# Row-maxima transfers of a four-layer attention chain begun by ScalarE instead of SyncE

## The edit

The two transfers of each MT leave SyncE's list. ScalarE begins them behind its own copy, after it has waited for the copy's semaphore. Sizes, addresses and semaphores of the transfers are the same.

```diff
@@ SyncE
-                    elif st.kind == "MT":
-                        wait_result(sp, w, "MT", s, a)
-                        for j in range(2):
-                            at = 64 * j + PENALTY_ROW
-                            sp.dma_start(q_st[s][at:at + 2, :, :].bitcast(F32),
-                                         neg_max_t[s][H * j:H * j + H, :].bitcast(F32)).then_inc(m_dma[s].sem, 16)
                     elif st.kind == "OUT":
@@ ScalarE
                     elif kind == "MT":
                         wait_misc_full(act, w, u)
                         nc.scalar.copy(neg_max_t[s], misc[b][0:2 * H, 0, :]).then_inc(misc_free[b].sem, 1)
+                        wait_result(act, w, "MT", s, a)
+                        for j in range(2):
+                            at = 64 * j + PENALTY_ROW
+                            nc.scalar.dma_start(q_st[s][at:at + 2, :, :].bitcast(F32),
+                                                neg_max_t[s][H * j:H * j + H, :].bitcast(F32)).then_inc(m_dma[s].sem, 16)
```

## What the kernel has to compute

```python
Q, K, V = q_in @ wq + bq, k_in @ wk + bk, k_in @ wv + bv      # 16 heads of 16 features
scores = einsum('bqhd,bkhd->bhqk', Q, K) / scale
scores = where(mask, scores, -inf)
attn = softmax(scores, axis=-1)                                # exp(score - row maximum) / row sum
out = einsum('bhqk,bhkd->bqhd', attn, V) @ wo + bo
# then residual sums, layer norms, and in L1 and in the last layer a feed-forward of width 1024
```

## Baseline

| | before |
|---|---|
| median of 3 runs | 6961.5 us |
| profiled execution | 6962.87 us, span 6961.1 us |
| TensorE matmul busy | 6265.3 us, 90% |
| VectorE busy | 3476.9 us, 50% |
| ScalarE busy | 2974.0 us, 43% |
| chain that ended last | PE 65%, DVE 10%, ACT 7%, issue 7%, DMA 4%, SPq 3% |

### One profiled run, no edit

The page is one execution under the profiler, slowest core; times in us unless marked ns, Lnnn a source line. Parts: engine busy times, 40 slices in busy tenths (PEclk is TensorE's granted clock), DMA queues, the critical chain, the costliest instruction groups (busy, mean ns, idle before and its releaser), DMA issues.

```text
span 6961.1 us, 114083 instructions
## 1 busy us (share of the span) xinstructions
PE 6265.3 (90%) x41950; PEld 4100.9 (59%) x41950; DVE 3476.9 (50%) x7306; ACT 2974.0 (43%) x6465; POOL 216.3 (3%) x464
## 2 busy tenths in 40 slices
PE   7898998989989898998989989899898998989988
PEld 4655665556655656656556565565655656556555
DVE  4454545545455454554545545455454554545544
ACT  3344443444444344443435434354343443434433
POOL 0000000000000000000000000000000000000000
PEclk9999999999999999999999999999999999999999
DMA  1332223323132222222232233222332223322133
GB/s 66 54 44 46 47 40 54 41 46 49 38 53 42 46 49 47 48 38 51 47 53 39 38 55 50 49 40 34 55 53 46 44 29 67 44 46 45 30 65 41
DMA packets 292280, 325.42 MB, mean 47 GB/s; under 512 B 43312, under 2 KB 282736, under 8 KB 283504
## 3 DMA queue, kind: packets, MB, share of 16 engines
q1 hardware_dynamic: 291696, 317.53, 27.5%
HBM read 102.42 MB, written 8.39 MB: 16 GB/s over the span
## 4 chain that ended last, share of the span: by engine, by line
PE 65%; DVE 10%; ACT 7%; issue 7%; DMA 4%; SPq 3%; POOL 1%; DVEq 0%; ACTq 0%; POOLq 0%
PE misc L693 28%; PE acc L719 6%; DVE neg_max L1122 4%; PE wide L783 4%; PE wide L806 3%; PE acc L754 3%; PE misc L852 3%; PE misc L701 3%; PE wide L738 2%; ACT probs L962 2%; PE misc L829 2%; PE misc L878 2%; PE misc L888 2%; SPq L581 2%; DMA q_st<-inner 2%
## 5 line engine op out<-in xcount | busy, mean ns | idle before, releaser
L1122 DVE TENSOR_REDUCE neg_max<-wide 128x4 f32<-128x1024 f32 x1024 | 1217.4, 1221 | 471.3 <-PE wide L806 468.1
L953 ACT ACTIVATE probs<-wide 128x1024 f32<-128x1024 f32 x768 | 785.8, 1028 | 398.8 <-PE wide L783 308.6
L806 PE MATMUL wide<-k_wide,q_st 63*128 63x256 f32 x4096 | 483.9, 328 | 215.3 <-DMA k_wide<-inner 126.5
L719 PE MATMUL acc<-probs,v 128*32 128x256 f32 x8192 | 612.9, 390 | 29.0 <-ACT probs L953 23.7
L806 PEld LDWEIGHTS wide<-k_wide,q_st 63*128 63x128 f32 x4096 | 305.4, 191 | 539.8 <-issue 361.0
L962 ACT ACTIVATE probs<-wide,top 128x256 f32<-128x256 f32 x1024 | 471.9, 478 | 218.9 <-DVE top L1138 204.1
L813 PE MATMUL misc<-pen,ident_b 128*128 128x512 bf16 x1752 | 495.1, 398 | 40.6 <-issue 28.6
L783 PE MATMUL wide<-q_st,k_wide 64*128 64x256 f32 x4096 | 491.8, 325 | 43.8 <-ACT probs L953 14.6
L783 PEld LDWEIGHTS wide<-q_st,k_wide 64*128 64x128 f32 x4096 | 300.5, 185 | 367.1 <-issue 260.1
L693 PE MATMUL misc<-x_t,wf 128*128 128x256 f32 x2048 | 474.7, 384 | 3.6 <-issue 1.7
L1138 DVE TENSOR_REDUCE top<-wide 128x2 f32<-128x512 f32 x512 | 329.3, 685 | 286.7 <-PE wide L738 286.7
(11 more groups left out here) (120 smaller groups left out, 8941.5 us busy)
## 6 DMA issues: line engine op xcount, KB each, us to landing
q_st<-inner SPq DMA_DIRECT2D x768, 128.0 KB
k_wide<-inner SPq DMA_DIRECT2D x768, 128.0 KB
wf<-in_w1f SPq DMA_DIRECT2D x16, 1024.0 KB, 5.0
wg<-in_w1g SPq DMA_DIRECT2D x16, 1024.0 KB, 7.4
wf<-in_w5f SPq DMA_DIRECT2D x16, 1024.0 KB, 4.8
wg<-in_w5g SPq DMA_DIRECT2D x16, 1024.0 KB, 6.9
c_t<-in_ctx_t SPq DMA_DIRECT2D x32, 256.0 KB, 2.9
x_t<-in_x_t SPq DMA_DIRECT2D x32, 256.0 KB, 3.9
```

What stands on the lines that cost most here:

```text
L719: ins = mm(acc[r:r + SLOT, 0:S], v16[s][:, kt, h:h + SLOT], probs[d][:, j, pp, :], start=kt == 0, stop=kt == QT - 1, skip_group_check=True)
L806: ins = mm(wide[d][:, j, qt, :], q_st[s][rr, n, qt * P:qt * P + P], k_wide[s][rr, n, :], start=a != SA and qt == 0, stop=True, skip_group_ ...
L953: ins = fn(probs[d][:, :, :, :], wide[d][:, :, :, :], ACT.Exp, scale=SCALE[a])
L1122: v.tensor_reduce(neg_max[s][:, :, PAIRS + n::H].rearrange("p t j -> p j t"), wide[d][:, :, :, :], AX_X, ALU.max, negate=True).then_inc(wi ...
```

## Timing with the edit

New time over old: 1.0122, so slower.

The changed kernel took 7048.04 us (median of 4 runs, 7028.9 to 7068.83 us) against 6960.73 us before; the ratio is 1.0122, with a 95% interval of 1.011 to 1.0134. It is slower by 87 us. The four runs differ more than runs of the kernel before, and they go with TensorE's mean granted clock: 7028.9 us at 0.978, 7040.36 at 0.976, 7055.72 at 0.973, 7068.83 at 0.971 (before: 0.982). The profiled one is the run of 7055.72 us.

A forecast was written before the change was run, and what follows sets the result against it. TensorE was taken as busy for 90% of the span, with no single engine setting every step. A hold of 33 to 42 us less a gain of 4 to 10 us gave about 29 us slower: 6990 us, range 6950 to 7040 us.

The forecast's parts named there:

- What the change could remove: TensorE's waits for the MT transfers, 39.1 us, mostly issue and flight that stay; a tenth to a quarter saved, 4 to 10 us.
- The cost of an issue: On ScalarE behind each MT copy: 654 ns per issue as on SyncE, 1.3 us per MT, 167 us in all.
- The share of the hold that reaches the end: Of ScalarE's 167 us behind the MT copies, a fifth to a quarter delays the end, 33 to 42 us; the rest is absorbed.
- the sum: Whole kernel: 33 to 42 us of ScalarE hold less 4 to 10 us of gain, about 29 us slower.
- The opposite case: ScalarE absorbs every hold; separate queue and relieved SyncE halve the 39.1 us: about 6942 us; chance of over 0.2% faster 0.15.

## Afterwards

### Why the prediction was wrong

**Main cause.** The two issues, 621 ns each, hold ScalarE for about 1.4 us behind its copy of the maxima. Behind two of the eight such copies of a turn (stream 1 in the attention SA, stream 0 in CA) TensorE is about to need what ScalarE does next. With ScalarE beginning only those two pairs of transfers the kernel took 7041.79 us, 1.0111 times the kernel before; with only the other six, 1.0022 times; the whole change is 1.0122. The gaps that this opens cost twice: 2.46 us a turn as plain stall, 39 us in all, and about 54 us because TensorE is longer at a granted clock of 1.2 GHz (382.6 us, 249.9 before). Half of the extra time lies right behind these gaps, where the clock of the kernel before stayed at 2.4 GHz; most of the rest lies at the joints of the turns, where it fell before too.

**What the change could remove was small: right, and smaller yet than forecast.** The prediction said that SyncE already stood waiting at every copy, and hoped for 4 to 10 us of the 39.1 us that TensorE waited for the transfers. These waits went from 39.1 to 37.3 us, 1.8 us less. The Trainium skill, in "DMA: Bandwidth & Descriptors", section "Issuing engines are not separate DMA queues", says that starting transfers from several engines at once saves only the time to initiate them, "which is usually small relative to the DMA itself". This trace agrees that little else is saved. Small the issues were not: two took 1.27 us on an engine whose next instruction was wanted, where one of these transfers took 2.31 us in the chain of the kernel before.

**The cost of an issue: right.** The 654 ns that an issue took on SyncE were carried over to ScalarE; there it took 621 ns.

**The share of the hold that reaches the end: right in sum by luck, wrong in shape.** The estimate was that a fifth to a quarter of the 167 us of hold reaches the end, 33 to 42 us; the stall alone is 39 us. The share was a guess from ScalarE's busy time, and the stall isn't spread: 0.78 and 1.35 us behind two of the eight steps, 0.30 us behind a third, about nothing behind five. Half of the hold cost a fifth of the loss (six small copies instead of issues, 0.70 us instead of 1.4 us: ratio 1.0026), since it delayed TensorE by only 0.05 us behind the step of SA and by 0.56 us behind that of CA. A share of the total hides this; the timeline behind each of the eight steps shows it.

**The step that failed: the sum had no term for the clock.** It counted the hold that reaches the end less the gain and came to 29 us slower, where the kernel lost 87 us. TensorE's granted clock, 0.982 before, was left out, as if a new gap could not change it. Two things show that the difference is the clock's and that the gaps bring it down. In the changed kernel, turn by turn, the loss is 2.46 us plus 0.41 us for each extra us at 1.2 GHz: 39 us of stall and 54 us of clock make the 93 us between the profiled runs. And when the changed kernel got four pairs of matmuls a turn, read by nobody, in the two gaps, the falls behind them vanished, the mean clock of the profiled run went from 0.973 to 0.980 and the median time from 7048.04 to 7014.33 us. Its profiled run is 52 us above that of the kernel before: 39 us of stall, which is unchanged, and about 12 us, by the same 0.41, for the 30 us of extra time at 1.2 GHz that are left.

**The opposite case**, that the second queue and a relieved SyncE would bring 6942 us, did not come: of the 39.1 us of waits 37.3 us stayed, and SyncE still waits 95 times for ScalarE at the transfers of Q, for 1120.3 us (764.1 before).

**What stays open.** With SyncE beginning everything and ScalarE held by fourteen small copies the stall is the same, 2.53 us a turn, but the kernel took only 7018.75 us, 1.0084 times the kernel before: the clock fell behind the first of the two places as often (8 of 15 turns) and behind the second never (11 of 15 in the changed kernel), and the joints of the turns had no extra low clock. So the hold is shown to make the stall, and the gaps to bring the clock down; why it came down less with these copies is open, and about 30 us hang on it. Two things narrow it. The gaps at the second place were cut otherwise: TensorE waited longer there for the transfers and then 0.52 to 1.01 us, not 1.3 us, for the transposes. And ScalarE's issues on the second queue are neither needed for falls at that place nor enough to fix their number: with SyncE beginning everything and thirteen copies as the hold the clock fell there in 4 of 15 turns, and with ScalarE beginning the transfers of just the two steps, with nearly the same gaps as in the changed kernel, in 3 of 15.

### What to carry to other kernels

An engine that begins a transfer pays for it in its own time: look at what stands next in its list behind each issue, and let an engine do it whose next instruction nobody waits for. Where the granted clock already falls in some stretches, count a new gap in TensorE's work at more than its length, and give the loss a term for the clock; here the stall was 2.46 us a turn and the loss 5.4 us. The clock of the stretch itself gave no warning: before the change it was 1.00 at both places, and 0.86 at the joint of the turns. A share of busy time (ScalarE 43%) did not tell whether a hold is absorbed; what TensorE next waits for behind each hold did.

### What the runs showed of the hardware

The granted clock fell behind gaps of 1.83 to 1.84 us and of 1.29 to 1.35 us in stretches in which TensorE was otherwise busy, and stayed at 1.2 GHz for 3.4 us; at that level a pair of matmuls with 512 columns took 1.06 us instead of 0.59 us. It doesn't fall in each turn, though the gaps are there in each (8 and 11 of 15). Four runs of this one program spread over 40 us, 7028.9 to 7068.83 us, with mean clocks from 0.978 to 0.971. An estimate from these numbers: 0.007 of the clock are about 99 us at 1.2 GHz, and at 0.41 us each they cost 40 us. Where the clock fell in the three runs without a trace is not known. Two matmuls that nobody reads, put twice into each gap, were worth more than they cost: 7014.33 us, not 7048.04.
